# Splitting an attention step: the second tile's energies behind the sum's piece on TensorE, its row maximum behind the sum's addition and statistics on VectorE

**Trace summary.** One profiled execution on the slowest core, in us unless ns is written; L12 is line 12 of the kernel. 1 busy time (PEld: TensorE's weight loads), 2 busy tenths in 40 slices (PEclk: granted clock), 3 DMA queues, 4 the chain that ended last, 5 costly groups with the idle time before them and its releaser, 6 DMA issues.

```text
span 2204.3 us, 28482 instructions
## 1 busy us (share of the span) xinstructions
PE 2173.1 (99%) x10208; PEld 1013.8 (46%) x10208; DVE 1523.2 (69%) x2705; ACT 904.1 (41%) x1593; POOL 970.9 (44%) x717
## 2 busy tenths in 40 slices
PE   6999999999999999999999999999999999999999
PEld 2444444444444444454444444444544444444444
DVE  6888888888888888885545454554575656565653
ACT  5667677677767767662111111111341111111110
POOL 1211222222122122165444444454587767777776
PEclk8999999999999999999999999999999999999999
DMA  6677778887877777777777676767758677676763
GB/s 181 155 171 181 171 182 183 181 176 177 183 178 182 177 163 177 173 201 221 180 207 191 196 197 195 203 189 201 215 155 237 177 210 183 206 192 200 193 195 101
DMA packets 625100, 409.77 MB, mean 186 GB/s; under 512 B 524864, under 2 KB 542272, under 8 KB 624832
## 3 DMA queue, kind: packets, MB, share of 16 engines
q1 hardware_dynamic: 620352, 391.18, 69.4%
q10 hardware_dynamic: 4608, 16.78, 2.8%
HBM read 181.41 MB, written 100.66 MB: 128 GB/s over the span
## 4 chain that ended last, share of the span: by engine, by line
PE 91%; DVE 3%; issue 3%; ACT 2%; POOL 1%; DMA 0%; SPq 0%; ACTq 0%; POOLq 0%; DVEq 0%
PE ps_s L981 20%; PE ps_e L981 13%; PE ps_e L1530 10%; PE ps_e L1532 10%; PE ps_e L1531 10%; PE ps_g L1532 5%; PE ps_g L1530 5%; PE ps_g L1531 5%; PE ps_g L981 3%; PE ps_s L1530 3%; PE ps_s L1532 3%; PE ps_s L1531 3%; DVE uc L445 1%; PE ps_e L387 1%; POOL ul L574 0%
## 5 line engine op out<-in xcount | busy, mean ns | idle before, releaser
L1306 POOL TENSOR_TENSOR xr<-xr,run 128x512 f32<-128x512 f32 x256 | 354.4, 1394 | 307.6 <-DVE run L1464 232.5
L574 POOL TENSOR_TENSOR ul<-u,uh 128x512 f16<-128x512 f32 x126 | 155.4, 1237 | 613.1 <-ACT uh L649 514.5
L1530 PE MATMUL ps_e<-wc,uc 128*128 128x512 f16 x1024 | 388.1, 379 | 0.9 <-issue 0.6
L1532 PE MATMUL ps_e<-wc,uc 128*128 128x512 f16 x1024 | 388.1, 379 | 0.0
L1531 PE MATMUL ps_e<-wc,uc 128*128 128x512 f16 x1024 | 388.1, 379 | 0.0
L1402 ACT ACTIVATE un<-u32n 128x512 f16<-128x512 f32 x192 | 115.4, 626 | 506.2 <-DVE u32n L463 214.9
L981 PE MATMUL ps_s<-pt,vh 128*128 128x512 f16 x1024 | 306.3, 381 | 4.4 <-DMA pt<-pn 4.4
L468 DVE TENSOR_TENSOR un<-u32n,un 128x512 f16<-128x512 f32 x192 | 245.1, 1295 | 39.5 <-ACT un L1402 35.3
L677 ACT ACTIVATE pf<-ps_e,nbias,e_scale 128x512 f32<-128x512 f32 x256 | 198.5, 776 | 136.4 <-DVE nbias L822 136.1
L1478 DVE SCALAR_TENSOR_TENSOR xr<-ps_e,a_ffn,xr 128x512 f32<-128x512 f32 x64 | 48.1, 751 | 277.4 <-PE ps_e L1532 265.8
L839 DVE SCALAR_TENSOR_TENSOR pn<-pf,rinv,pn 128x512 f16<-128x512 f32 x256 | 180.9, 748 | 58.2 <-ACT pn L687 54.1
(11 more groups left out here) (165 smaller groups left out, 3640.3 us busy)
## 6 DMA issues: line engine op xcount, KB each, us to landing
xb<-in_x SPq DMA_DIRECT2D x64, 512.0 KB, 5.6
x_scratch<-xb SPq DMA_DIRECT2D x64, 512.0 KB, 4.4
u32n<-x_scratch SPq DMA_DIRECT2D x32, 1024.0 KB, 7.1
xr<-x_scratch SPq DMA_DIRECT2D x64, 512.0 KB, 6.6
acc_scratch<-xr SPq DMA_DIRECT2D x64, 512.0 KB, 4.7
xr<-acc_scratch SPq DMA_DIRECT2D x64, 512.0 KB, 6.7
out<-xr SPq DMA_DIRECT2D x63, 512.0 KB, 5.0
wscan<-in_L_ffn_W ACTq DMA_DIRECT2D x32, 512.0 KB, 4.1
```

Of the source, the lines that this page charges most:

```text
L574: nc.gpsimd.tensor_tensor(ul[:, ct, cols], u32[:, ct, :], uh[:, ct, cols], ALU.subtract).then_inc(s_ul, 1)
L1306: nc.gpsimd.tensor_tensor(o, o, run[:, h, :], ALU.add).then_inc(s_add, 1)
L1530: nc.tensor.matmul(bank[:, :], hi, wh, start=k == 0, stop=False)
L1532: ins = nc.tensor.matmul(bank[:, :], lo, wh, start=False, stop=k == HK - 1)
```

**Starting point.**

| what | value |
|---|---|
| time, median of 3 runs | 2204.93 us |
| the profiled execution's own time | 2206.27 us |
| its span in the trace | 2204.3 us |
| busy over the span: PE, DVE, ACT, GpSimd (POOL) | 99%, 69%, 41%, 44% |
| mean granted TensorE clock | 0.995 |
| DVE row maxima from 200 to 900 us (two per step) | 196, so 98 steps |
| transposes of the probabilities, issue to landing, 490 to 520 us (least, median, most) | 4.3, 5.2, 6.0 us |

**Computes.**

```python
def _L0_xattn_ref(pcd_up, pcd_down, Wq, Wk, Wv, Wskip):       # pcd_up = layernorm(x): (16, 256, 2048)
    q = jnp.einsum('oc,bcn->bon', Wq, pcd_up)                 # pcd_down = ctx: (16, 256, 512)
    k = jnp.einsum('oc,bcm->bom', Wk, pcd_down)
    v = jnp.einsum('oc,bcm->bom', Wv, pcd_down)
    scale = jnp.sqrt(jnp.asarray(q.shape[1], dtype=q.dtype))
    energy = jnp.einsum('bcn,bcm->bnm', q, k) / scale
    attention = jax.nn.softmax(energy, axis=-1)
    x = jnp.einsum('bnm,bcm->bcn', attention, v)
    return jnp.einsum('oc,bcn->bon', Wskip, pcd_up) + x

x = x + jnp.tanh(g_xattn[0]) * _L0_xattn_ref(_layernorm(x), ctx_1024, Wq, Wk, Wv, Wskip)
x = x + jnp.tanh(g_ffn[0]) * _L0_ffn_ref(_layernorm(x), ...)   # linear 2048 -> 2048 with LoRA, all in float32
```

**Patch.** PE: in steps 3 to 124 the energies of the first tile stand ahead of the piece of the sum, and those of the second tile behind it. DVE: in all 128 steps the second tile's row maximum and bias move from ahead of the addition and the two statistics to behind them, straight ahead of the reciprocal of the row sums. ScalarE, GpSimd and the DMA queues keep their lists; the work is the same.

```diff
                 for g in range(NG):                 # VectorE
                     b, m = divmod(g, STEPS)
-                    for t in range(2):
-                        row_max(g, t)
-                        row_bias(g, t)
+                    row_max(g, 0)
+                    row_bias(g, 0)
                     if g >= LAG + 1:
                         add_piece(dve, g - LAG - 1)
                     n = g + 11
                     if n // STEPS < B:
                         stats_of(n // STEPS, n % STEPS)
                     if g >= LAG + 2:
                         sum_stats(dve, g - LAG - 2)
+                    row_max(g, 1)
+                    row_bias(g, 1)
                     row_sum(g)
                     row_scale(g)
...
-                def energy(g):                      # TensorE
+                def energy(g, tiles):
...
-                    for t in range(2):
+                    for t in tiles:
...
                 for g in range(NG):
                     b, m = divmod(g, STEPS)
-                    energy(g)
+
+                    late = LAG <= g < NG - LAG
+                    energy(g, (0,) if late else (0, 1))
                     if g == 1:
                         pe.wait_ge(s_gv, 1)
                         g_or_v(0, 3)
                     if g >= LAG:
                         sum_piece(g - LAG)
+                    if late:
+                        energy(g, (1,))
```

**After the run.** Run time went up by 4.8%.

The changed kernel takes 2309.4 us (median, 2306.6 to 2314.76) against 2204.58 us of the kernel before on the same chip: a ratio of 1.048 (95% interval 1.0468 to 1.0492), 4.8% slower, 104.8 us. The profiled execution took 2306.76 us, with a span of 2304.8 us.

What follows compares the result with a forecast made beforehand. PE set the attention's time before; VectorE was to take over as the bound. New wait of 122 us, less 14 us of slack and 14 us of GpSimd wait, left some 94 us: 2299 us, range 2270 to 2335 us.

Steps and rivals of the forecast that it cites:

- PE was full in the attention, VectorE nearly so, with about 0.11 us of slack per step: Attention's middle: PE busy 698 of 700 us, VectorE 608; VectorE's waits for PE, 10.7 us, are its slack.
- The new wait, 128 x 0.95 = 122 us: VectorE, between second tile's bias and reciprocal: idles through the second exponential, about 0.95 us per step with the handover, 122 us.
- 14 us of slack: VectorE's slack against PE in the attention, 128 x 0.11 us, taken off the new wait.
- 14 us of the wait for GpSimd's maximum: VectorE's wait of 1.5 us in each batch shrinks by about 0.95 us, 15 x 0.95, taken off.
- The wait for the probabilities' high half stays: VectorE's chain in the attention: the moved statistics fill nothing else, so this wait is unchanged; nothing taken off.
- Reordering PE's matmuls was given no price: PE in the attention: reordering its matmuls removes none of them; no term in the sum.
- the way to the other side: PE's new order spreads the exponentials, VectorE never waits for the second, time stays 2205 us; chance within 0.2% 0.04.
- If the transposes bind as well, it is more: PE's transposes, asked for later against the sum's piece, may bind too; loss above some 94 us, no size given.

**Why the prediction was right in direction and size, and where it missed.**

The main cause of the measured 104.8 us is one wait in VectorE's list. With the second tile's maximum and bias straight ahead of the reciprocal of the row sums, VectorE idles through the second exponential, 0.94 us in each of 128 steps. With VectorE's new order alone, TensorE's being that of before, the kernel took 2304.6 us, 98.6 us more than the kernel before; with the same order but the two statistics instructions put behind the second maximum, where they run during that exponential, it took 2203.5 us, as long as the kernel before.

- *PE was full in the attention, VectorE nearly so, with about 0.11 us of slack per step.* Right: VectorE's idle time ahead of the row maxima, in which it waited for PE, fell from 21.2 to 10.6 us over the attention, and what was beyond that became time. The prediction read this from what ended VectorE's idle time, not from its busy share, which fell from 608 to 556 us in 700 us as it became the bound. The higher busy time would have named PE: after the change it is busy 641 of 700 us and VectorE 556, yet with VectorE's order alone, at the same shares (642 and 557 us), a change of VectorE's list takes away the whole loss. The Trainium skill, page "Perfetto Trace Analysis", section "Optimization Strategy", says to find the gaps of the engine that one works on and what each of them waits for. The trace agrees: the gap that counts is the 0.94 us ahead of each reciprocal, and it waits for the exponential.
- *The new wait, 128 x 0.95 = 122 us.* Right: the idle time ahead of the reciprocals grew by 118.2 us. The trace of the kernel before gave it to some 3%, because the exponential and the read of its sum stood there as they run, only hidden.
- *14 us of slack and 14 us of the wait for GpSimd's maximum come back.* Right, a little off in size: the idle time ahead of the row maxima fell by 10.6 us, and that ahead of GpSimd's maximum by 16.0 us.
- *The wait for the probabilities' high half stays.* Off by a little: it fell from 58.2 to 48.3 us, while VectorE's idle time ahead of the low halves of G and V rose by 9.6 us, so the two cancel.
- *Reordering PE's matmuls was given no price, and the way to the other side had it absorb the wait.* This step failed. With TensorE's new order alone, VectorE's being that of before, the kernel took 2276.9 us, 70.8 us slower. The second energies are then ready a piece of the sum, 3.88 us, later, and VectorE loses the store of finished energies on which its short steps drew: in the kernel before, those of a batch's sixth step were done 2.9 us ahead of their maximum, and here 0.1 us. VectorE waits for them, 89.7 us over the attention for 21.2 before. A second way adds to it: as VectorE's addition stands behind the second maximum, maximum, bias and addition (1.66 us to the piece's start), PE's whole piece of the sum (4.06 us) and the energies (1.31 us) form a circle of 7.05 us, longer than PE's own 6.46 us of a step without products of G or V. With late energies and the addition put ahead of the second maximum, which cuts the circle, the kernel still took 2262.0 us. In the measured change this hardly showed: VectorE, slowed by its own wait, came to the energies later, and waited for them only 0.7 us from 200 to 900 us. The losses of the two halves alone sum to 98.6 + 70.8 = 169 us, and the measured change, with both, makes 104.8. So it is luck that a forecast without this price came near.
- *If the transposes bind as well, it is more.* They came to hold up PE, but did not set the time. From 200 to 900 us PE waited for them 38.4 us with both halves and 23.4 us with VectorE's order alone, but VectorE, which set the time, waited for PE's energies 0.7 us and not at all. The two losses, 104.8 and 98.6 us, differ by 6.2 us.

So 2299 us was forecast and 2309.4 us measured. The path to the main cost held. The sum lacked a term for VectorE's busy time in the attention, which grew by 10.5 us for the same instructions, and a second cost, two thirds of the whole by itself, lay beneath the first, unseen. What stays open is how much of that second cost is the lost store alone: in the run with late energies and the circle cut, VectorE's two short steps of each batch account for 2.7 of the 3.5 us by which the batch is longer than before, but no run gives the store back with all else left as it was. Putting the late energies 12 matmuls earlier, ahead of the sum's attention part, left 14.4 of TensorE's 70.8 us, with VectorE's old order.

**What to carry to other kernels.**

When an instruction is moved in an engine's list, look at what stands between it and the first instruction that needs the answer from another engine: independent work there is what hides the answer's latency, and here two statistics of 1.2 us hid 0.94 us. When two engines are both nearly full, price a new order on each of them by itself and don't add the two, since the longer wait hides the other; and when one is mended, expect the other to appear. Where an engine's steps are uneven, ask how far ahead its inputs are finished: here 2.9 us of store became 0.1 us, and the short steps grew by more than 1 us each. Judge such a kernel by what ends each engine's idle time: VectorE, which set the time here, was busy 556 of 700 us, and TensorE, which waited, 641.

**What was not expected of the hardware.**

The same 2705 instructions of VectorE were counted busy 12.7 us longer after the change, 10.5 us of it in the attention. In the timelines they overlap when they follow one another without a wait: in the changed kernel an addition of 0.74 us at 506.90 is followed by the statistics at 507.56, 0.66 us later, and statistics of 0.68 us by the next instruction after 0.59 to 0.60 us. So an instruction's recorded duration overstates its price in a full list. A list that is broken by a wait loses some of that overlap: in the attention the durations added one by one grew only from 900.9 to 902.0 us, so nearly all of the 10.5 us is overlap lost. With VectorE's order alone the attention's busy time is 816.9 us, and with the wait covered by the statistics 807.1 us. The other 2.1 us fall in the feed-forward layer, which isn't touched; their cause is open. The granted TensorE clock was 1.00 in the stretch from 200 to 900 us both before and after, though PE was idle 58 us of it after the change in place of 2 us.
